# Half of the attention contexts normalised in transposed form, with sums from sixteen columns of ones and on-chip row moves

**Profiler page.** The page is one execution under the profiler, slowest core; times in us unless marked ns, Lnnn a source line. Parts: engine busy times, 40 slices in busy tenths (PEclk is TensorE's granted clock), DMA queues, the critical chain, the costliest instruction groups (busy, mean ns, idle before and its releaser), DMA issues.

```text
span 2402.7 us, 54871 instructions
## 1 busy us (share of the span) xinstructions
PE 2303.7 (96%) x15556; PEld 1843.8 (77%) x15557; DVE 1677.2 (70%) x4903; ACT 1103.7 (46%) x2072; POOL 1403.1 (58%) x2357
## 2 busy tenths in 40 slices
PE   6899999999999999999999999999999999997998
PEld 6677887777777777788777777777788777766776
DVE  4777777777777777777776677777777777753664
ACT  1344444444444544444444445444444444444664
POOL 3366555566555666555556556666555566552776
PEclk8799999999999999999999999999999999998999
DMA  5334455444444444454444344444545544433552
GB/s 144 60 79 94 105 106 106 106 100 98 87 92 94 94 93 92 101 106 106 106 101 99 79 91 93 92 93 97 106 106 106 105 100 95 86 83 115 191 188 98
DMA packets 153805, 246.03 MB, mean 102 GB/s; under 512 B 36258, under 2 KB 96034, under 8 KB 153762
## 3 DMA queue, kind: packets, MB, share of 16 engines
q1 hardware_dynamic: 141092, 211.96, 41.6%
q0 software_dynamic: 12672, 33.58, 3.8%
HBM read 58.76 MB, written 52.43 MB: 46 GB/s over the span
## 4 chain that ended last, share of the span: by engine, by line
PE 65%; DMA 11%; DVE 7%; issue 7%; POOL 4%; ACT 3%; SPq 2%; DVEq 0%; POOLq 0%; ACTq 0%
PE ffn_bank L1340 21%; DMA q_pad<-ctxT 10%; PE score_bank L1517 9%; PE ffn_bank L1500 9%; PE mix_bank L1536 8%; PE score_bank L1451 5%; PE mix_bank L1340 4%; PE score_bank L1376 2%; POOL normed L536 2%; ACT probs L732 1%; DVE x L1050 1%; POOL out_rows L668 1%; PE score_bank L1340 1%; PE ffn_bank L1702 1%; PE mix_bank L1409 1%
## 5 line engine op out<-in xcount | busy, mean ns | idle before, releaser
L612 POOL TENSOR_SCALAR_AFFINE_SELECT probs<-probs 128x256 f32<-128x256 f32 x1280 | 567.6, 483 | 49.1 <-ACT probs L732 48.6
L732 ACT ACTIVATE probs<-score_bank 128x512 f32<-128x512 f32 (+1 forms) x1024 | 477.1, 555 | 229.2 <-PE score_bank L1517 228.4
L1500 PE MATMUL ffn_bank<-w,hidden 128*128 128x256 f32 x2048 | 497.4, 382 | 0.0
L1500 PEld LDWEIGHTS ffn_bank<-w,hidden 128*128 128x128 f32 x2048 | 366.6, 191 | 37.1
L1090 DVE TENSOR_REDUCE row_max<-score_bank 128x2 f32<-128x256 f32 x1024 | 383.7, 417 | 0.0
L1027 DVE COPY_PREDICATED probs<-wraps,v_ones 128x256 f32<-128x256 uint32 x512 | 279.4, 611 | 125.6 <-ACT probs L732 125.5
L1083 DVE COPY_PREDICATED score_bank<-wraps_half,score_bank 128x128 f32<-128x128 uint32 x1024 | 250.6, 290 | 140.7 <-PE score_bank L1451 134.9
L1517 PE MATMUL score_bank<-q_pad,k_stack 98*128 98x512 f32 (+1 forms) x1024 | 317.7, 412 | 19.8 <-DMA q_pad<-ctxT 18.8
L1451 PE MATMUL score_bank<-k_stack,q_pad 96*128 96x192 f32 (+2 forms) x2048 | 322.3, 288 | 7.7 <-DVE row_max L1090 6.8
L1451 PEld LDWEIGHTS score_bank<-k_stack,q_pad 96*128 96x128 f32 x2048 | 297.2, 196 | 38.3 <-DVE row_max L1090 5.0
L717 ACT ACTIVATE hidden<-ffn_bank,b_col 128x512 f32<-128x512 f32 x256 | 176.2, 688 | 324.8 <-PE ffn_bank L1340 324.8
(11 more groups left out here) (205 smaller groups left out, 3932.6 us busy)
## 6 DMA issues: line engine op xcount, KB each, us to landing
q_pad<-q_h SPq DMA_DIRECT2D x512, 128.0 KB, 2.4
k_stack<-k_h SPq DMA_DIRECT2D x512, 64.0 KB, 2.0
q_pad<-q_l SPq DMA_DIRECT2D x256, 128.0 KB, 2.4
attended<-shape_constants SPq DMA_DIRECT2D x32, 544.0 KB, 10.9
x_in<-in_L_attn_x SPq DMA_DIRECT2D x32, 512.0 KB
k_stack<-k_l SPq DMA_DIRECT2D x256, 64.0 KB, 2.0
hidden<-attended SPq DMA_DIRECT2D x18, 512.0 KB, 4.0
ctxT<-attended SPq DMA_DIRECT2D x8, 512.0 KB, 4.3
```

The costliest lines, as they stand in the source:

```text
L612: done = nc.gpsimd.affine_select(out=block[:, s], in_=block[:, s], compare_op=ALU.is_ge, fill=0.0, base=0 if sign == 1 else WINDOW - P, pa ...
L732: nc.scalar.activation(probs[:, p % 4, 4 * P * kc:4 * P * kc + n], score_bank[kc][:, 0:n], ACT.Exp, scale=SCALE).then_inc(exp_done, 1)
L1500: last = mm(bank[:, D * (t % 2):D * (t % 2) + D], hidden[:, m, P * t:P * t + P], w2[:, m, :], start=m == 0, stop=m == NM - 1)
```

**Starting point.**

| | before |
|---|---|
| time, median of 3 (lowest, highest) | 2389.27 us (2386.95, 2390.91) |
| profiled execution: its time, span | 2404.46 us, 2402.7 us |
| granted TensorE clock, mean | 0.982 |
| busy: TensorE, VectorE, ScalarE, GpSimd | 96%, 70%, 46%, 58% |
| chain that ended last: TensorE, DMA, VectorE, issue | 65%, 11%, 7%, 7% |

**Reference program.**

```python
x = x + attn_block(_layernorm(x))
x = x + tiles_block(_layernorm(x))

def attn_block(x):
    h = layer_norm(x, ln1_w, ln1_b)
    q, k, v = (h @ W + b).reshape(B, L, 16, 16) for (W, b) in q, k, v
    attn = softmax(einsum('blhd,bmhd->bhlm', q, k) / 4 + bias)   # j > i or i - j > 128 masked
    ctx = einsum('bhlm,bmhd->blhd', attn, v).reshape(B, L, D)
    x = x + ctx @ Wo + bo
    return x + gelu(layer_norm(x, ln2_w, ln2_b) @ W1 + b1) @ W2 + b2

def tiles_block(x):                    # idx depends on the position alone
    idx = argmax(einsum('sp,tp->st', pe, sign(tile_sigs)), -1)
    return (einsum('bsd,tod->bsto', x, W) + b) at idx
```

**Modification.** Heads 0 to 7: each head's 32 context rows become sixteen sums (sixteen columns of ones) and sixteen values. Ten transfers per pass bring the values and the sums of these heads to the rows where the output product wants them (`ctx_low`, `low_sums`); VectorE takes the reciprocal of the sums and multiplies; ScalarE and VectorE form the two rounded parts. Heads 8 to 15 stay on the old way, with half the transposes. The q bias leaves TensorE's product and is added by ScalarE's activations, which now also write the full q to `q_l`. The zeroing transfer goes out after the rows of maxima. One quarter of a `down` product moves between the halves of `scores_T(b, 0)`. In the first pass the bias, the weights' parts and the row table are formed in another order and partly on other engines; a second store at the end no longer waits for the first.

```diff
@@ SyncE, attention
-                if stored is not None:
-                    zero_slots(b - 1)
                 for half in range(2):
                     until(sp, maxT_done, b, half + 1)
...
+                if stored is not None:
+                    zero_slots(b - 1)
+                for g in range(2):
+                    gather_low(b, g, ahead)
+
+            def gather_low(b, g, ahead):
+                until(sp, ctx_saved, b, g + 1)
+                apart(sp, "SP")
+                if g == 0:
+                    if ahead:
+                        until(sp, nT_ready, b, 2 * KD)
+                        apart(sp, "SP")
+                    if not (isinstance(b, int) and b < 2):
+                        until(sp, y23_stored, b - 2, 16 * NT // 2)
+                        apart(sp, "SP")
+                for dst, moves in ((ctx_low, ((HD, 0, 2 * HD), (5 * HD, 2 * HD, 2 * HD))),
+                                   (low_sums, ((0, 0, HD), (3 * HD, HD, 2 * HD), (7 * HD, 3 * HD, HD)))):
+                    for r0, r1, n in moves:
+                        sp.dma_start(dst[4 * HD * g + r1:4 * HD * g + r1 + n, :], ctxT[r0:r0 + n, g, :]).then_inc(low_in, 16)
@@ GpSimd, at the end
             store(NB - 1, 0)
-            until(pool, y_stored, NB - 1, 32)
@@ ScalarE
             def q_hi(b, g):
...
                 for par in range(2):
-                    nc.scalar.activation(q_h[:, g, :, par, :], ffn_bank[0][:, :].rearrange("p (i r) -> p i r", r=HALF), ACT.Copy,
+                    nc.scalar.activation(q_h[:, g, :, par, :], q_psum, ACT.Identity, bias=head_bias[:, par, g:g + 1],
                                          scale=parity[:, par:par + 1]).then_inc(qkh_done, 1)
+                for par in range(2):
+                    nc.scalar.activation(q_l[:, g, :, par, :].bitcast(F32), q_psum, ACT.Identity,
+                                         bias=head_bias[:, par, g:g + 1], scale=parity[:, par:par + 1])\
+                        .then_inc(q_full, 1)
@@ ScalarE, values: one activation for heads 0 to 7, one for 8 to 15
+                nc.scalar.activation(low, src[:, :, 0:NLOW * HD].rearrange("p t (h d) -> p t h d", d=2 * HD), ACT.Copy)
+                nc.scalar.activation(high, src[:, :, NLOW * HD:].rearrange("p t (h d) -> p t h d", d=HD),
                                      ACT.Copy).then_inc(v_done, 1)
+            def low_hi(b):
+                until(act, low_done, b, 1)
+                nc.scalar.activation(cn_h[:, 0, :], ctx_low, ACT.Copy).then_inc(cTh_done, 1)
@@ ScalarE, iteration
                 if ahead:
                     q_hi(b + 1, 0)
                     k_hi(b + 1, 0)
+                if b is not None:
+                    low_hi(b)
@@ VectorE
+            def normalise_low(b):
+                until(dve, low_in, b, 16 * 10)
+                nc.vector.reciprocal(low_sums, low_sums).then_inc(low_inverse, 1)
+                until(dve, low_inverse, b, 1)
+                nc.vector.tensor_tensor(ctx_low, ctx_low, low_sums, ALU.mult).then_inc(low_done, 1)
+
+            def low_rest(c):
+                until(dve, cTh_done, c, 1)
+                nc.vector.tensor_tensor(cn_l[:, 0, :], ctx_low, cn_h[:, 0, :].bitcast(F32), ALU.subtract)\
+                    .then_inc(cTl_done, 1)
...
                 if c is not None:
+                    low_rest(c)
                     normalise(c)
...
                     if ahead:
                         q_lo(b + 1, 0)
                         k_lo(b + 1, 0)
+                    normalise_low(b)
                     save_ctx(b, 3)
@@ TensorE
             def context_to_rows(c):
...
-                    for g in range(4):
+                    for g in range(2, 4):
...
             def project_qk(b, g, i, part=None):
...
-                ], [(q_bias_rows[:, g, :], all_ones[:, :].unsqueeze(1).broadcast_to([P, NT, P]))] if i == 0 else [],
-                    part=part)
+                ], part=part)
...
             def context_transposes(c, b):
...
-                    for k in range(KD):
-                        last = nc.tensor.transpose(mix_bank[k][:, P * t:P * t + P], ctxn[:, t, P * k:P * k + P],
+                    last = nc.tensor.transpose(mix_bank[1][:, P * t:P * t + P], ctxn[:, t, :], ident[:, :])
@@ TensorE, iteration
-                    for i in range(2, 5):
+                    for i in range(2, 4):
                         down(c, i // 4, i % 4)
+                if c is None:
+                    route_rows()
                 if b is not None:
-                    scores_T(b, 0)
+                    scores_T(b, 0, (0, 1))
+                    if c is not None:
+                        down(c, 1, 0)
+                    scores_T(b, 0, (2, 3))
```

More of the change, by code:

```diff
@@ L43 @@
 VW = HD + 1
+PW = 3 * HD
+NLOW = NH // 2
+V_HIGH = NLOW // 2 * PW + HD
+V_COLS = V_HIGH + NLOW * VW + HD
 MAX_AT = 5
@@ L119, in build @@
         wraps_half = sb("wraps_half", [P, HALF], U32)
-        columns = sb("columns", [P, 10])
+        columns = sb("columns", [P, 14])
         parity, qkv_bias, eps_col, warm = columns[:, 0:2], columns[:, 2:8], columns[:, 8:9], columns[:, 9:10]
-        q_bias_rows = sb("q_bias_rows", [P, KD, P], F32R)
+        head_bias = columns[:, 10:14].rearrange("p (a g) -> p a g", g=KD)
         wqkv_h = sb("wqkv_h", [P, KD, 3 * D], F32R)
@@ L140, in build @@
         x2 = sb("x2", [P, NT, D])
-        ctxn = normed
+        normed_flat = normed[:, :, :].rearrange("p t d -> p (t d)")
+        ctx_low = normed_flat[:, 0:L]
+        ctxn = normed_flat[:, L:2 * L].rearrange("p (t d) -> p t d", d=P)
         nT_h = sb("nT_h", [P, KD, L], F32R)
@@ L149, in build @@
         k_stack = sb("k_stack", [P, NPAIR, L], F32R)
-        v_ones = sb("v_ones", [P, NT, NH * VW + HD])
+        v_ones = sb("v_ones", [P, NT, V_COLS])
         probs = sb("probs", [P, 4, 7 * 2 * P])
@@ L158, in build @@
         cn_l = sb("cn_l", [P, KD, L], F32R)
+        low_sums = y_23[:, :, :].rearrange("p t d -> p (t d)")
         hidden = sb("hidden", [P, NM, L])
@@ L175, in build @@
         unit_scale, unit_std, unit_shift = (inv_sum[:, i, :].rearrange("p (r t) -> p r t", r=RUN) for i in range(3))
-        assert NH * VW + HD >= (NH - 1) * VW + 32
-        zeros = v_ones[:, 0, NH * VW:NH * VW + 1].broadcast_to([P, P])
+        assert V_COLS >= V_HIGH + (NLOW - 1) * VW + 32
+        zeros = v_ones[:, 0, V_COLS - HD:V_COLS - HD + 1].broadcast_to([P, P])
         staged = probs[:, :, :].rearrange("p a b -> p (a b)")
@@ L207, in build @@
         setup_dve = sem("setup_dve")
-        bias_step = sem("bias_step")
+        high_weights = sem("high_weights")
         ready = sem("ready")
@@ L228, in build @@
         qkh_done = counted("qkh_done", 6)
+        q_full = counted("q_full", 4)
         qkl_done = counted("qkl_done", 6)
@@ L249, in build @@
         ctxn_done = counted("ctxn_done", NT)
-        cT_ready = counted("cT_ready", KD)
+        cT_ready = counted("cT_ready", 1)
+        low_in = counted("low_in", 16 * 10)
+        low_inverse = counted("low_inverse", 1)
+        low_done = counted("low_done", 1)
         cTh_done = counted("cTh_done", KD)
@@ L264, in build @@
         y_done = counted("y_done", 2)
-        y_stored = counted("y_stored", 16 * NT)
+        y_stored = counted("y_stored", 16 * NT // 2)
+        y23_stored = counted("y23_stored", 16 * NT // 2)
         y_rows_step = counted("y_rows_step", 1)
@@ L282, in until @@
             eng.wait_ge(s, b * PER[id(s)] + k)
-        passed = {"DVE": sem("passed_by_dve"), "Pool": sem("passed_by_pool")}
+        passed = {"DVE": sem("passed_by_dve"), "Pool": sem("passed_by_pool"), "SP": sem("passed_by_sp")}
         def apart(eng, name):
@@ L331, in build @@
         BIAS_LO = 32
-        all_ones = sb("all_ones", [P, P], F32R)
+        all_ones = q_pad[:, 0, 0:P]
         unit_cols = RUN * D
@@ L462, in _ @@
             sp.dma_start(we_raw[3], We[6:8].rearrange("e (o p) d -> p e o d", p=P)).then_inc(p2_raw, 16)
-            until(sp, y_stored, NB - 2, 16 * NT)
+            until(sp, y23_stored, NB - 2, 16 * NT // 2)
             sp.sem_inc(x2_free, 1)
-            until(sp, y_stored, NB - 1, 16 * NT)
+            until(sp, y_stored, NB - 1, 16 * NT // 2)
+            until(sp, y23_stored, NB - 1, 16 * NT // 2)
             def load_unit(m, i):
@@ L494, in _ @@
             nc.gpsimd.memset(eps_col[:, :], EPS).then_inc(pool_step, 1)
-            nc.gpsimd.memset(all_ones[:, :].bitcast(F32), 1.0).then_inc(pool_step, 1)
+            pool.wait_ge(pool_step, 3)
+            nc.gpsimd.memset(k_stack[MAX_ROW:MAX_ROW + 2, :, :].bitcast(F32), -1.0).then_inc(pool_step, 1)
             pool.wait_ge(pool_step, 4)
-            nc.gpsimd.memset(k_stack[MAX_ROW:MAX_ROW + 2, :, :].bitcast(F32), -1.0).then_inc(pool_step, 1)
-            pool.wait_ge(pool_step, 5)
-            nc.gpsimd.memset(v_ones[:, :, 0:NH * VW].rearrange("p t (h w) -> p t h w", w=VW)[:, :, :, 0:1],
```

(146 more changed lines are left out.)

15 lines of the change are left out of this document (2 added, 13 removed).

**Effect.** Change in run time: -1.3%.

The changed kernel takes 2355.77 us (median of 4, 2355.0 to 2360.04) against 2388.61 us: a ratio of 0.9866, 95% interval 0.9848 to 0.9883, so 32 to 33 us less. 15 us less were forecast.

What follows compares the result with a forecast made beforehand. TensorE was taken to set the pace where the loop changes; a pass came to nothing (-1.8 - 0.6 + 2.4), leaving first pass (about 10), end (about 2) and 0.1 a pass: 2389 - 15 = 2374 us, range 2315 to 2412.

Steps and rivals of the forecast that it cites:

- the right sign: Whole kernel: forecast to become faster, chance 0.53, against 0.13 for within 0.2% and 0.34 for slower.
- TensorE's work: TensorE in each pass: fewer context transposes, fewer later transposes and no q-bias product save about 1.8 us a pass.
- wait for VectorE: TensorE before its context transposes: waits some 2.2 us for the last context copy; 2.4 a pass in the sum.
- the sum for one pass: One pass of the loop: -1.8 - 0.6 + 2.4 us, so the change is worth nothing there.
- the old wait for the rows of maxima: Largest-row transfers, no longer behind the zeroing transfer: give back most of 18.8 us in all, 0.6 a pass.
- the first pass and the end: Outside the loop: shortened bias chain and row table save about 10 us, one wait for a store about 2.
- 0.1 a pass: Passes where TensorE was not the last: a gain of 0.1 us a pass is left.
- The transposes: TensorE: eight of sixteen context transposes go, 0.87 us a pass, and four of eight later ones, 0.45.
- the bias products: TensorE: the q-bias product goes, once per half, 0.26 us each.
- the reciprocal and the multiply: VectorE, ahead of the last context copy: an estimated 3.6 us for 512 columns of reciprocal, some 0.7 for the multiply.
- ScalarE's two more activations: ScalarE queue: two more q activations per half add perhaps 0.2 us.
- A reciprocal at the rate of a copy: VectorE's new step: at a plain copy's rate it would cost 0.7 us and the time would be near 2315.

**Why the prediction had the right sign and half the size.**

The main cause of the 33 us: TensorE was relieved of 2.29 us of work in each of 31 passes, and could use it only because the zeroing transfer had been moved behind the rows of maxima; a reciprocal on VectorE took 1.91 us a pass of it back. With the reciprocal replaced by a copy the kernel took 2298.02 us; with the zeroing transfer put back ahead of the rows of maxima and all the rest of the change kept it took 2409.41 us, more than the kernel before. In us over the run, from times and from pass lengths of the profiles: transfer moved -18 (measured alone), TensorE's work -2.29 x 31 = -71, wait for VectorE +1.91 x 31 = +59, first pass -7, end +3, together -34; measured -33.

- **The failed step is the sum for one pass, "-1.8 - 0.6 + 2.4, nothing"**: TensorE's saving, less the old wait for the rows of maxima, plus the new wait for VectorE. The runs showed -2.29, -0.6 and +1.91, so about 1 us less a pass and some 30 us over 31 passes. Each of the three was named rightly; what the sum leaves out is that the first counts only together with the second. Two sizes were off by half a microsecond, both to the same side, and a small difference of large terms carries that 31 times: 0.5 x 31 is 15 us for each.
- **The right sign was in part luck.** The forecast of -15 came from the first pass and the end (-12) and 0.1 a pass (-3), with nothing from the sum for a pass; by the runs about 30 of the 33 us lie in the passes. The first pass and the end, some 8 us too high, hid part of the error.
- **TensorE's work, forecast 1.8 us a pass, was 2.29.** The transposes (0.87 and 0.45 forecast, 0.87 and 0.38 measured) and the bias products (0.52, and about 0.5) were read rightly. Two things were left out: one bank less has to be rounded behind the transposes back, 0.22 us a pass, and the quarter of the `down` product that was moved between the transposed scores, which was not counted at all. Putting this quarter back costs 0.23 us a pass in the profile and 6 to 10 us in time (2365.72 us).
- **The wait for VectorE, forecast 2.4 us a pass, was 1.91.** The mechanism was right: the reciprocal and the multiply stand ahead of the last context copy, and TensorE waits for that copy, 54.4 us in all. The reciprocal took 3.34 us where 3.6 had been worked out from those of four and sixteen columns; the multiply, whose 0.7 stood in none of the rows named for it, took 0.69. ScalarE's two more activations, forecast 0.2, cost 0.1 at most: VectorE was free for the reciprocal 3.02 us before TensorE was ready for the transposes, in place of 3.40, and 0.26 of that is the bias product that TensorE no longer does. The page "VectorE: DVE Perf Modes" of the Trainium skill (section "First, the fixed hardware budget") says that Reciprocal runs as an iterative divide with a repeat count of 8; no run here shows the count. The trace does show a reciprocal far dearer than a copy, 3343 against 455 ns on the same tile.
- **A reciprocal at the rate of a copy** was put at 2315 us, the low end of the range. By the prediction's own terms the wait of 2.2 us would then be gone in 31 passes, which gives about 2306; measured with a copy in its place, 2298.02.
- **The rows of maxima, forecast 0.6 us a pass, were 0.6 in time when moved alone** (2374.72 against 2392.59 us). But the reasoning that TensorE sets the pace of the kernel before was incomplete. SyncE's queue set it: issuing the transfers of q and k parts for a sequence (31.6 us), the zeroing transfer with the rows of maxima landing behind it (11.8), and the work from the transposed scores to the q and k parts of the next sequence (22.2) close a ring of 65.6 us, the whole pass, with TensorE 0.6 us a pass below. The parts do not add: the rest of the change without the move cost 17 us, the move alone gave 18, and together they gave 33.
- **First pass and end, forecast -12, were -4 to -7.** The second pass began 7.4 us earlier; the store that no longer waits for another showed no gain (the end was 2.8 us longer, within the 9 us by which it varies between runs of the same end).

**What to carry to other kernels.**

Where a stretch is close to balanced, the sum is a small difference of large terms: count every moved piece, also those that seem neutral, and give the range, not the middle, the weight. Before a saving on the busiest engine is booked, follow the queue that issues the transfers round one pass: if it closes a ring as long as the pass, nothing saved elsewhere counts until a transfer is moved, and the move looks small when it is tried alone. Putting a late step behind the copy that the busiest engine waits for helps only if no other engine that feeds it waits for the same step: here ScalarE did, and the shift cost 5%.

**What the runs showed of the hardware.**

- A reciprocal of 128x512 in 32-bit took 3.34 us on VectorE, a copy of the same tile 0.455 us; a reciprocal of eight columns, read from PSUM, took 197 ns.
- Transfers of 16 KB that were issued 2.3 us after one of 544 KB on the same queue landed some 8.5 us after their issue (at most 10.6, kernel before); with the large one behind them, in the changed kernel, all 128 landed within 2.1 to 2.7 us (median 2.3).
- TensorE's granted clock fell to 0.50 inside an idle stretch of 4.0 us, in a pass with the last context copy ahead of the reciprocal, and was back at 1.00 some 5 us after the work had resumed; in the changed kernel, with a wait of 1.6 us in each pass, it was 1.00 over the loop (240 to 2090 us).
